# Attention scores in plain float32, a pair of heads on the two row halves of TensorE

**Trace summary.** How to read it: one execution, slowest core, us unless ns; L and a number is a source line. 1 busy time by engine, 2 the same in 40 slices (tenths; PEclk the granted TensorE clock), 3 DMA queues, 4 the chain that set the end, 5 groups by cost and what they waited for, 6 DMA issues and landing times.

```text
span 639.1 us, 12997 instructions
## 1 busy us (share of the span) xinstructions
PE 552.6 (86%) x4212; PEld 490.1 (77%) x4212; DVE 426.2 (67%) x1729; ACT 348.1 (54%) x1039; POOL 323.5 (51%) x420
## 2 busy tenths in 40 slices
PE   1748756789999999999999999999999999977964
PEld 1437535679988888898889888997899888966964
DVE  5587453369666976697668766877688567754842
ACT  2125855466755675667665766666556656511210
POOL 2379788754665386529562956195619400210101
PEclk9957967899999999999999999999999999987976
DMA  6080131101100100010101010101010101010000
GB/s 186 2 296 2 37 107 42 36 2 34 34 2 3 35 24 20 3 34 2 43 3 34 2 43 1 35 1 43 2 35 1 44 1 35 3 42 2 1 8 9
DMA packets 26483, 20.54 MB, mean 32 GB/s; under 512 B 1432, under 2 KB 24488, under 8 KB 26288
## 3 DMA queue, kind: packets, MB, share of 16 engines
q1 hardware_dynamic: 26416, 19.71, 11.0%
HBM read 18.50 MB, written 1.20 MB: 31 GB/s over the span
## 4 chain that ended last, share of the span: by engine, by line
PE 38%; POOL 20%; DVE 18%; ACT 10%; issue 9%; DMA 3%; SPq 0%; DVEq 0%; POOLq 0%; ACTq 0%
PE bank_m L460 5%; POOL q_raw L929 4%; POOL qn L936 4%; DVE hid L1229 4%; POOL bias_b L273 4%; PE bank_d L559 3%; PE bank_d L534 3%; POOL oT L944 3%; ACT prob L764 3%; PE bank_pv L443 2%; DVE acc L1252 2%; ACT act_g L783 2%; PE bank_s L420 2%; POOL bias_b L274 2%; PE bank_m L392 2%
## 5 line engine op out<-in xcount | busy, mean ns | idle before, releaser
L764 ACT ACTIVATE prob<-prob,s_min 128x129 f32<-128x129 f32 (+1 forms) x256 | 114.3, 450 | 60.7 <-DVE s_min L1061 60.7
L273 POOL TENSOR_TENSOR bias_b<-bias_all,mask_row 128x257 f32<-128x257 f32 x120 | 85.3, 711 | 12.7 <-DVE mask_row L1104 12.7
L1061 DVE CUSTOM_DVE_ANT_0 prob<-bank_s,bias_b 128x129 f32<-128x129 f32 (+1 forms) x256 | 81.1, 354 | 13.6 <-issue 13.6
L534 PE MATMUL bank_d<-down,hid 128*128 128x128 f32 x576 | 77.6, 278 | 6.6 <-DVE acc L1252 6.4
L420 PE MATMUL bank_s<-kT_hi,qT 128*128 128x130 f32 (+1 forms) x256 | 77.3, 326 | 6.2 <-DVE s_min L1061 3.5
L929 POOL TENSOR_TENSOR q_raw<-q_raw,rn 128x512 f32<-128x512 f32 x32 | 33.6, 1050 | 88.1 <-DVE rn L1044 88.1
L534 PEld LDWEIGHTS bank_d<-down,hid 128*128 128x128 f32 x576 | 70.0, 191 | 9.6 <-DVE acc L1252 9.5
L421 PE MATMUL bank_s<-kT_lo,qT 128*128 128x130 f32 (+1 forms) x256 | 73.8, 288 | 0.0
L773 ACT ACTIVATE probT<-bank_pt 128x384 f32<-128x384 f32 x128 | 62.0, 484 | 20.9 <-PE bank_pt L431 20.4
L1229 DVE SCALAR_TENSOR_TENSOR hid<-act_g,bank_g 128x512 f32<-128x512 f32 x72 | 49.2, 684 | 31.6 <-ACT act_g L783 30.7
L1238 DVE TENSOR_TENSOR hid<-hid,bank_u 128x512 f32<-128x512 f32 x96 | 63.8, 665 | 3.3
(11 more groups left out here) (195 smaller groups left out, 1602.3 us busy)
## 6 DMA issues: line engine op xcount, KB each, us to landing
sq<-bias_by_distance SPq DMA_DIRECT2D x32, 256.0 KB, 4.0
hid<-in_split SPq DMA_DIRECT2D x9, 295.0 KB, 4.7
bias_all<-bias_by_distance SPq DMA_DIRECT2D x4, 512.0 KB, 5.9
down<-in_down SPq DMA_DIRECT2D x1, 1984.0 KB, 11.3
out<-norm SPq DMA_DIRECT2D x8, 128.0 KB, 3.6
x_sb<-in_x SPq DMA_DIRECT2D x1, 896.0 KB, 8.9
bias_b<-in_split SPq DMA_DIRECT2D x1, 584.0 KB, 4.9
oT<-in_rows SPq DMA_DIRECT2D x1, 384.0 KB, 5.7
```

The source lines that it names most:

```text
L273: engine.tensor_tensor(bias_b[:, h, SB1:SB1 + S + 1], bias_all[:, h, :], mask_row[:, SB1:SB1 + S + 1], ALU.add)
L534: mm = nc.tensor.matmul(bank_d[:, t * D:(t + 1) * D], hid[:, h0:h0 + P], dn("w2", e * HC + c), start=(c == 0), stop=(c == HC - 1))
L764: i = nc.scalar.activation(p[:, at:at + w], p[:, at:at + w], ACT.Exp, scale=-1.0, bias=s_min[:, h % 4, t:t + 1], accum_out=s_sum[:, t, h:h ...
L1061: i = V.tensor_tensor_reduce(out=prob[:, h % 4, at:at + w], in0=bank_s[h % 2][:, at:at + w], in1=bias_b[:, h, at:at + w], scale=1.0, scala ...
```

**Old kernel.**

| | before |
|---|---|
| median of 3 runs | 640.16 us |
| profiled execution, its own time | 640.91 us |
| its span | 639.1 us |
| mean granted TensorE clock | 0.944 |
| TensorE busy | 552.6 us (86%) |
| VectorE busy | 426.2 us (67%) |
| ScalarE busy | 348.1 us (54%) |
| GpSimd busy | 323.5 us (51%) |
| GpSimd `q_low` pass (L936), one | 1.2 to 1.3 us |

**Computes.**

```python
q = (xn @ Wq).reshape(b, n, 16, 64).transpose(0, 2, 1, 3)
k, v = split(xn @ Wkv)                      # one head of 64 for all 16 query heads
k = concatenate([null_key, k], axis=1)      # 257 keys
q = l2norm(q) * q_scale
k = l2norm(k) * k_scale
sim = einsum('bhid,bjd->bhij', q, k) * 8.0
sim = sim + attn_bias                       # relative position bias, then causal and token masks
attn = softmax(sim, axis=-1)
```

**Patch.** Keys and queries are kept in plain float32 and not split. A query head takes 64 columns of `qn`, so one transpose turns a pair of heads, the first onto rows 0 to 63 and the second onto rows 64 to 127. `kT` holds the keys in both row halves. The scores of a pair are issued together, each head on its own 64 rows and into its own bank. GpSimd's normalisation writes `qn` itself; ScalarE's `q_high`, GpSimd's `q_low` and VectorE's `k_low` are gone. The spread inverse sums (`r_rep`) have their own buffer, so GpSimd's squares no longer wait for it, nor its load for the squares.

```diff
-        qn = sb("qn", [P, T, HEADS, 2 * DH])
+        qn = sb("qn", [P, T, HEADS * DH])
-        kT_hi, kT_lo = sb("kT_hi", [P, SW], F32R), sb("kT_lo", [P, SW], F32R)
-        qT = sb("qT", [P, 2, 2, S], F32R)
+        kT = sb("kT", [P, SW])
+        qT = sb("qT", [P, 2, S])
+        r_rep = sb("r_rep", [P, PAIRS // 2, S])
...
-                if i == 0 and parts(b)["pre"]:
-                    sp.wait_ge(ss_ready, (b + 2) * QROUNDS)
...
-                for j in range(2):
-                    for t in range(T):
-                        mm = nc.tensor.transpose(bank_m[:, (j * T + t) * P:(j * T + t + 1) * P], qn[:, t, 2 * p + j, :],
-                                                 ident)
+                for t in range(T):
+                    mm = nc.tensor.transpose(bank_m[:, t * P:(t + 1) * P], qn[:, t, p * P:(p + 1) * P], ident)
                 mm.then_inc(m_full, 1)
 
-            def scores(h, bq, use=None):
-
-                if use is not None:
-                    pe.wait_ge(m_free, use + 1)
-
-                wait(pe, s_read, bq * HEADS + h - 1)
-                q = qT[:, h // 2 % 2, h % 2, :]
-                for t, (at, w) in enumerate(((SB0, P + 2), (SB1, S + 2))):
-                    dst = bank_s[h % 2][:, at:at + w]
-                    nc.tensor.matmul(dst, q[:, t * P:(t + 1) * P], kT_hi[:, at:at + w], start=True, stop=False)
-                    mm = nc.tensor.matmul(dst, q[:, t * P:(t + 1) * P], kT_lo[:, at:at + w], start=False, stop=True)
-                mm.then_inc(s_full, 1)
+            def scores(g, bq, use):
+                pe.wait_ge(m_free, use + 1)
+
+                wait(pe, s_read, bq * HEADS + 2 * g)
+                q = qT[:, g % 2, :]
+                for t, (at, w) in enumerate(((SB0, P + 1), (SB1, S + 1))):
+                    for j in range(2):
+                        rows = slice(j * DH, (j + 1) * DH)
+                        mm = nc.tensor.matmul(bank_s[j][:, at:at + w], q[rows, t * P:(t + 1) * P], kT[rows, at:at + w],
+                                              start=True, stop=True)
+                        if t == T - 1:
+                            mm.then_inc(s_full, 1)
...
-                    if att and ahead < HEADS:
-                        scores(ahead, b, m_use(f"QP{ahead // 2}", b, has) if ahead % 2 == 0 else None)
+                    if att and ahead < HEADS and ahead % 2 == 0:
+                        scores(ahead // 2, b, m_use(f"QP{ahead // 2}", b, has))
...
-            def q_high(g, b):
...
-                    if pre and 10 <= h < 10 + GROUPS:
-                        q_high(h - 10, b)
...
-                if k == 0:
-                    wait(pool, o_scaled, 2 * b)
...
+                if g == GROUPS - 1 and b >= 0:
+                    pool.wait_ge(m_full, m_use("QP7", b, has) + 1)
-                nc.gpsimd.tensor_tensor(q, q, inverse[:, :, :, None].broadcast_to([P, T, 4, DH]),
-                                        ALU.mult).then_inc(qm_ready, 1)
-
-            def q_low(g, b):
...
+                nc.gpsimd.tensor_tensor(normed, q, inverse[:, :, :, None].broadcast_to([P, T, 4, DH]),
+                                        ALU.mult).then_inc(qn_ready, 1)
...
-            def k_low(b):
-                dve.wait_ge(k_hi, b + 2)
-                key_low(SB1, bank_m[0:DH, 0:S])
-                key_low(SB0, bank_m[0:DH, 0:P]).then_inc(m_free, 1)
```

More of the change, by code:

```diff
@@ L230, in build @@
         cond_rep = probT[0:DH].rearrange("p a s -> p (a s)")[:, 4 * P:4 * P + B * P].rearrange("p (b n) -> p b n", b=B)
-        r_rep = sq[:].rearrange("p a s -> p (a s)").rearrange("p (g s) -> p g s", s=S)
         r_dram = bass.AP(rel_dram.tensor, 0, [[REL, T * HALF], [1, P]])
@@ L296, in build @@
         xn_ready, sq_ready, ss_ready = sem("xn_ready"), sem("sq_ready"), sem("ss_ready")
-        qm_ready, qh_ready, qn_ready = sem("qm_ready"), sem("qh_ready"), sem("qn_ready")
-        kn_ready, val_ready, k_hi = sem("kn_ready"), sem("val_ready"), sem("k_hi")
+        qn_ready = sem("qn_ready")
+        kn_ready, val_ready = sem("kn_ready"), sem("val_ready")
         batch_bias, mask_ready, half_bias = sem("batch_bias"), sem("mask_ready"), sem("half_bias")
@@ L569, in turn @@
                     ahead = h + LEAD
-                    if att and ahead < HEADS:
-                        scores(ahead, b, m_use(f"QP{ahead // 2}", b, has) if ahead % 2 == 0 else None)
-                    if pre and ahead >= HEADS:
-                        n = ahead - HEADS
-                        scores(n, b + 1, m_use(("KT", "QP1")[n // 2], b, has) if n % 2 == 0 else None)
+                    if att and ahead < HEADS and ahead % 2 == 0:
+                        scores(ahead // 2, b, m_use(f"QP{ahead // 2}", b, has))
+                    if pre and ahead >= HEADS and ahead % 2 == 0:
+                        n = (ahead - HEADS) // 2
+                        scores(n, b + 1, m_use(("KT", "QP1")[n], b, has))
                     if moe and h == 3:
@@ L664, in _ @@
             k_transposes(-1, first)
+            pe.wait_ge(set_dve, NK_COLUMNS)
             scores(0, 0, m_use("KT", -1, first))
-            scores(1, 0)
             q_transposes(1, 0, -1, first)
-            scores(2, 0, m_use("QP1", -1, first))
+            scores(1, 0, m_use("QP1", -1, first))
             pe.wait_ge(set_dve, COND_COPIED1)
@@ L702, in copy_m @@
                 wait(act, m_full, u + 1)
-                src = each_reversed(bank_m[:]) if name[0:2] == "QP" else bank_m[:, 0:dst.free_size()]
+                src = bank_m[:, 0:dst.free_size()]
+                if name[0:2] == "QP":
+                    src = each_reversed(src)
                 if scale is None:
@@ L712, in copy_q @@
                 wait(act, s_full, bq * HEADS + 2 * p - 2)
-                copy_m(f"QP{p}", b, has, qT[:, p % 2, :, :].rearrange("p j (t s) -> p (j t) s", t=T)).then_inc(m_free, 1)
-            def q_high(g, b):
[L717 to L720, removed]
+                copy_m(f"QP{p}", b, has, qT[:, p % 2, :].rearrange("p (t s) -> p t s", t=T)).then_inc(m_free, 1)
             def copy_o(g, b, has):
@@ L753, in copy_k @@
                 wait(act, s_full, (b + 1) * HEADS)
-                copy_m("KT", b, has, kT_hi[:, SB1:SB1 + S], kscale[:, 0:1])
-                nc.scalar.activation(kT_hi[:, SB0:SB0 + P], bank_m[:, 0:P], ACT.Copy,
-                                     scale=kscale[:, 0:1]).then_inc(k_hi, 1)
+                copy_m("KT", b, has, kT[:, SB1:SB1 + S], kscale[:, 0:1])
+                nc.scalar.activation(kT[:, SB0:SB0 + P], bank_m[:, 0:P], ACT.Copy,
+                                     scale=kscale[:, 0:1]).then_inc(m_free, 1)
             def exps(h, b):
@@ L872, in _ @@
             act.wait_ge(set_dve, KT_ZEROED)
-            q_high(0, -1)
             copy_q(0, 0, -1, first)
@@ L876, in _ @@
             copy_q(1, 0, -1, first)
-            q_high(1, -1)
             exps(0, 0)
             exps(1, 0)
-            q_high(2, -1)
             exps(2, 0)
-            q_high(3, -1)
             for b in range(B + 2):
@@ L926, in normalise_q @@
                     pool.wait_ge(steps_pre, (b + 2) * PRE_STEPS)
-                q = q_raw[:, :, 4 * g * DH:4 * (g + 1) * DH].rearrange("p t (h d) -> p t h d", d=DH)
+                if g == GROUPS - 1 and b >= 0:
+                    pool.wait_ge(m_full, m_use("QP7", b, has) + 1)
+                q, normed = (x[:, :, 4 * g * DH:4 * (g + 1) * DH].rearrange("p t (h d) -> p t h d", d=DH) for x in (q_raw, qn))
                 inverse = rn[:, 0:T * HEADS].rearrange("p (t h) -> p t h", t=T)[:, :, 4 * g:4 * g + 4]
-                nc.gpsimd.tensor_tensor(q, q, inverse[:, :, :, None].broadcast_to([P, T, 4, DH]),
-                                        ALU.mult).then_inc(qm_ready, 1)
-            def q_low(g, b):
[L934 to L938, removed]
+                nc.gpsimd.tensor_tensor(normed, q, inverse[:, :, :, None].broadcast_to([P, T, 4, DH]),
+                                        ALU.mult).then_inc(qn_ready, 1)
             def scale_o(i, b):
@@ L953, in turn @@
                         batch_mask(h, b)
-                        if 10 <= h < 10 + GROUPS:
-                            q_low(h - 10, b)
                         if 9 <= h < 9 + GROUPS:
@@ L1000, in _ @@
             normalise_q(0, -1, first)
-            q_low(0, -1)
             pool.wait_ge(set_var, X_VAR)
@@ L1015, in _ @@
                     normalise_q(h // 2 + 1, -1, first)
-                if h in (1, 3, 5):
-                    q_low(h // 2 + 1, -1)
             for b in range(B + 2):
@@ L1299, in turn @@
                         token_low("YT", 0, col("g_out"), m)
-                    if pre and h == 12:
-                        k_low(b)
                     if tail:
@@ L1421, in null_key @@
                 chain.link(V.tensor_reduce(ss[:, NSUM - 1:NSUM], nk_sq[:, 0:DH], AX, ALU.add))
-            V.memset(kT_hi[:].bitcast(F32), 0.0)
-            V.memset(kT_lo[:].bitcast(F32), 0.0).then_inc(set_dve, 1)
```

(7 more changed lines are left out.)

**Forecast.** The prediction took TensorE to bound the kernel, busy 58.22 of 60 us in a steady stretch. Its terms summed as 640 - 36 + 13 - 3 = 614 us, with a range of 598 to 634.

**After the run.** Run time went up by 7.1%.

The kernel after the change takes 685.29 us (median of 4 runs, 683.03 to 686.96) against 640.07 us for the kernel before on the same chip: ratio 1.071, with a 95% interval of 1.067 to 1.075. It became about 45 us slower.

The account below looks back on a forecast made before the run.

Parts of the forecast that it names:

- 36 us saved on TensorE by cheaper scores and transposes: On TensorE over 64 pairs: overlapping row halves save 22 us on scores, two fewer query transposes a pair save 14 us.
- 3 us in the start-up: In the start-up, GpSimd, busy 19.35 of 20 us, loses four passes that write low halves: 3 us of gain.
- 13 us given back as waits: A pair's scores wait until both score banks are read by VectorE: 0.2 us for each of 64 pairs, 13 us.
- 0.80 taken over from the sum of values: A pair's scores on TensorE were likened to the weighted sum of values: 0.80 us a pair, saving 0.34 us.
- The strongest way to the other side: TensorE's row halves don't overlap: a pair's scores take about 1.45 us, the run about 656 us; slower was given 0.11.

**Why the prediction was wrong.**

The forecast was 614 us: 640 us less 36 us saved on TensorE by cheaper scores and transposes, less 3 us in the start-up, plus 13 us given back as waits. The measured time is 685 us.

**The main cause.** Issuing a pair's scores together took away the double buffering of the two score banks. Each pair needs both banks read, and VectorE reads the second head's bank a slot late, behind an expert's hidden tile. TensorE waited 51.1 us for such reads, in place of 3.5 us. With VectorE taking both minima in the slot of the scores and everything else of the change kept, the wait fell to 8.5 us and the time from 685.29 to 637.25 us. With the joint issue alone, on the old arithmetic, the time rose from 642.21 to 696.22 us.

**The first step that failed** is the size of that wait, "0.2 us for each of 64 pairs". The mechanism was named rightly; it measured (51.1 - 3.5) / 64 = 0.74 us a pair on average, unevenly spread. I had set VectorE's read about level with the end of TensorE's slot. In the trace the second read came 8.9 us behind the start of the scores that it reads (282.86 to 291.74), because VectorE also had the previous read, the accumulation and, at one place a turn, the 1.77 us of key normalisation ahead of it. VectorE in turn waits for TensorE in that loop: scores, gate matmuls, tanh, two passes over the hidden tile, read, and scores again. An engine with 45 of 60 us busy is not one that answers at once. Still, 48 us of waits in place of 13 would have made the sum 649 us and not 685.

**The second step that failed** is the 36 us saved. TensorE's busy time did not fall by 36 us; it rose from 552.6 to 558.2 us. The direction was right for the scores and transposes themselves. A pair's scores take 0.85 us, not the 0.80 taken over from the sum of values, and 1.14 before; two of four transposes saved 0.21 us a pair in this place. Summed over one steady turn at full clock by the distances between starts, scores take 9.0 us before and 7.0 with the new arithmetic and early reads, transposes 3.6 and 2.4 us: 3.2 us a turn, about 26 us over eight. But the sum took it that all else on TensorE stays as it was. In that turn TensorE's whole work fell only from 63.5 to 62.3 us, because other matmuls took longer (those of `down` with `hid` 10.97 us for 10.45, the transposes of `prob` 6.05 for 5.67, the first gate matmuls 3.75 for 3.28), and the turn itself only from 65.7 to 65.5 us. Why the others took longer no run isolates. With the old arithmetic in pairs and early reads the turn took 67.1 us, so the rest of the change is worth 1.5 us a turn in that order. What was still missing with the early reads, 637 us where 614 had been forecast, is chiefly this step.

**A term that was left out** is the clock. The sum priced TensorE's work at the full granted clock of the stretch before. Behind several of the pauses the grant fell to half for a while, and what ran then took longer: a pair's scores 1.59 us for 0.85, an output projection 5.39 us for 3.77. In a turn of 71.73 us (mean grant 0.98) TensorE was busy for 63.54 us, and in a turn of 65.71 us before for 63.46: the little that TensorE's work had fallen by was gone again, and the longer idle time is the whole difference. In a turn of 75.30 us (mean grant 0.93) it was busy for 66.63 us, 3.1 us more for the same work. Clock and wait were not varied apart; both went when the reads were moved (the granted clock was then 0.99 over 200 to 540 us, with 18 us of idle time in place of 38).

**The strongest way to the other side was the wrong one.** It was that the two row halves would not overlap, which was put at 1.45 us a pair, with no working given. They do overlap: the pair takes 0.85 us, and its two halves start 0.01 to 0.04 us apart. The Trainium skill, TensorEngine Tiling (Array Packing), section Key Properties, says that different tiles load weights and multiply in parallel; the trace agrees. The Trainium skill, TensorEngine Tiling (Array Packing), section PSUM Bottleneck, warns that tiling speeds up TensorE and not the emptying of the banks. The trace bears that out in a form of its own: VectorE's read of one head is as long as before (354 ns a pass in both kernels), and what cost was when it comes.

**The start-up** gained more than the 3 us forecast: the first output projection comes at 112.30 us, where it came at 122.01 (114.58 with the early reads). Whether this is GpSimd's lost passes no run isolates.

**What stays open.** Pairing costs 17 us even with the reads taken early (659.21 against 642.21 us on the old arithmetic). In the traces the first output projection comes 6.6 us later (128.60 for 122.01) and a turn takes 67.1 us for 65.7; the turn's part is spread over many small lines, and no run isolates it. It would account for most of why the change with early reads ends only 0.7% below the kernel before, and that 0.7% lies in the start-up. By the medians 642 + 17 for pairing - 22 for the rest of the change + 48 for the late read = 685 us; this closes because each term is the difference of two of these runs, and the late read was worth 48 us with the new arithmetic but 37 us with the old.

**What to carry to other kernels.**

When two producers of a double buffer are issued together, the buffer is single again: count how far behind the write the last read comes in the consumer's program order, not how long that read takes. Move the consumer's reads to where the data is made in the same change. A saving on one group of instructions is not yet one of the engine: compare the engine's whole work over a turn, and the turn's length. An engine at 97% has no room for a new wait, and on TensorE a wait is paid once as a pause and can be paid again as clock.

**What the runs showed of the hardware.**

- Two heads of 64 rows on the two row halves, plain float32 into two banks, 129 and 257 columns each: 0.85 us a pair from start to the next matmul at full clock (282.86 to 283.71 us in the kernel after), 1.59 us at half (292.53 to 294.12).
- After 2.25 us of idle time in an otherwise busy stretch TensorE's granted clock was 0.50 in the next 2.5 us and 0.81 in the 2.5 us behind. Not every such pause did it: in the kernel after, a pause of 1.93 us that ended at 324.94 us was followed by 1.00, while behind the same pause a turn later, which ended at 396.69 us, the output projection took 5.39 us for 3.77. Nor did it take such a pause: with the reads taken early the grant was 0.63 from 260.0 to 262.5 us, with no pause of TensorE above 0.36 us in the 10 us before.
